# Two layers of cross-attention and feed-forward on one core: DMA order and chunk splits of the key and value phase, and folded keys ahead of the base layer's last tile

## The chip, the cores and the metric

The kernel runs on one core of one Trainium2 chip. The metric is the device time of one execution in microseconds, taken as the median of several runs.

## The reference, cut to what matters

`x` is 4 x 256 x 512, `ctx` is 4 x 64 x 512, all in fp32. Layer 0 attends to 320 keys (the 64 of the context and the 256 of the layer's own input), layer 1 to the 64 of the context alone. Both have 32 heads of 128.

```python
x = x + L0_xattn(layernorm(x), ctx, Wq, Wk, Wv, Wo)      # 4 KV heads, 320 keys
x = x + L0_ffn(layernorm(x))    # x @ W_base.T + b_base + routed LoRA (8 experts, rank 16, top 2)
x = x + L1_xattn(layernorm(x), ctx, Wq, bq, Wkv, bkv, Wo, bo)   # 8 KV heads, 64 keys
x = x + L1_ffn(layernorm(x))    # ternary gate, up, down weights
```

## The kernel before

All engines are written out by hand in one block each, and they meet at semaphores. A product of fp32 operands is made of three matmuls (`product`, L1763 to L1767): every operand is split into a high part, which ScalarE (ACT) writes with a copy, and a low part, which VectorE (DVE) writes with a subtraction (value minus high part). So nearly every step is: PE fills a PSUM bank, ACT takes the high part from it, DVE the low part, and then PE, or a store, uses the pair. The program has these stages:

1. **Keys and values**, 48 blocks (`kv_blocks`). The weights come in twelve chunks of 512 KB into three raw places (`kvw_raw`, the tensor `prob`); `chunk_in(c)` loads chunk c when the chunk three before it begins, and `split_after` says after which block ACT and DVE split chunk c. For block n PE makes one product sum into one of four PSUM banks, ACT copies it to `kv_val` (`block_out`, L880 or L883) and writes the high part to one of four staging places (L887), after the store of block n - 4 out of that place has landed; DVE writes the low part (L1275), and SP stores the pair to DRAM (`store`, L445 to L457). PE may start block n when block n - 4 has been copied out (`kv_bank`). Blocks 0 to 15 are mostly keys with 512 columns; from block 16 on a block has 256 columns and twelve matmuls. Blocks 44 to 47 are made inside the first steps of attention.
2. In between, SP issues in one queue, in program order: the loads of constants (`const_loads`) and of the first `wo` rows (`load_wo(0)`), both when chunk 4 starts, at block 16; the keys of layer 0's first group (`load_k`, after blocks 20, 22, 24 and 26) and its values (`load_v`, after blocks 31, 34, 37 and 40). GpSimd (POOL) splits the first `wq` and `wo` rows as soon as they land (L682 to L694).
3. **Layer 0's attention**, 64 steps, bound by PE.
4. **Router, base layer and LoRA** (`router_lora`, `base`, `lora`): eight token tiles of 128. `base(tt)` is 13 matmuls and `lora(tt)` three more into one of four banks (4 to 7); DVE adds each bank to `xres` (L1490). Per two tiles DVE then makes the layer norm's sums (L1292, L1295), ACT the root (`ln_std`, L894), DVE the normalised rows (`ln_apply`, L1316); PE transposes them (`ln_T`, L1806), ACT and DVE split the transposes (`ln_hi`, L910; `ln_lo`, L1323).
5. **Layer 1's attention** (`folded`), 32 steps of a KV head and batch. The query weights are folded into the keys: step t multiplies K by one head's rows of `wqT` (four products, so twelve matmuls of 256 columns), ACT and DVE split the result (L1083, L1555). Four steps later PE multiplies the normalised input by these folded keys (scores) and makes the folded values, V times `wo`; two steps after that it makes the output. For each step POOL splits a `wq` row (L752 to L763, four instructions), and for two steps in four a `wo` row (L771, L773). Scores of step 4 wait for the keys of steps 0 to 3 and for half of the transposes; `values` waits for V1, which SP loads at step 6 (L596, L598), and for the `wo` split.
6. Layer 1's feed-forward network.

In PE's program the last tiles of the base layer and the first keys stand in this order: `base(6)`, `lora(6)`, `ln_T(2, 1)`, `base(7)`, `lora(7)`, keys 0, `ln_T(2, 2)`, keys 1, `ln_T(2, 3)`, keys 2, keys 3, scores of step 4. Keys 0 and 2 go to banks 4 and 5, keys 1 and 3 to banks 6 and 7. ACT has, after the roots: `ln_hi` of tiles 0 and 1, the last root, the load of the table for exp (L859), `ln_hi` of tiles 2 to 5, then the keys.

## Time and profile before

| | us |
|---|---|
| median of 3 runs (lowest, highest) | 1369.71 (1367.53, 1371.1) |
| the profiled execution's own time | 1367.06 |
| its span, first to last instruction | 1365.3 |
| PE matmul busy | 1321.0 (97%) |
| DVE busy | 906.0 (66%) |
| ACT busy | 734.3 (54%) |
| POOL busy | 633.0 (46%) |

The mean granted clock of PE is 0.994 of full speed. The page gives the busy tenths of PE in 40 slices of 34 us: 9 in 34 of them, 7 in the first and in the 25th, and 8 in the third, the 23rd, the 34th and the 35th. Matmuls overlap, so a busy PE says only that it did not stand idle; what it waited for is found in the timeline, where a row has its start, its length, and in brackets the idle time ahead of it with the instruction that ended it.

### The profile page before, as it was taken

The page shows a single profiled execution, that of the slowest core. Times are in us where ns is not written, and L with a number is a line of the kernel's source. Part 1 is how long each engine was busy: PE and PEld are TensorE (multiplying, and loading weights), DVE is VectorE, ACT ScalarE, POOL GpSimd, SP SyncE. Part 2 cuts the span into 40 slices and gives each one's busy share as a digit, 9 for nine tenths or more (in the row PEclk, how much of TensorE's full clock was granted, in tenths as well). Part 3 has the DMA queues.
Part 4 walks back from the last instruction along what each step waited for, and adds up shares of the span by engine and source line. Part 5 has one row for each costly group of instructions (what it writes and reads, how often), then busy time and mean ns, then how long its engine had stood idle before and what let it go on. Part 6 is the DMA issues. An engine that isn't in the chain of part 4 may idle for free. (4 is left out here: it accounts for less than half of the span.)

```text
span 1365.3 us, 24787 instructions
## 1 busy us (share of the span) xinstructions
PE 1321.0 (97%) x7320; PEld 1149.5 (84%) x7320; DVE 906.0 (66%) x1910; ACT 734.3 (54%) x1990; POOL 633.0 (46%) x944
## 2 busy tenths in 40 slices
PE   7989999999999999999999897999999998899999
PEld 6889888888888888888888687999999986688887
DVE  6436666666666666666666766777877777776675
ACT  6556545554554545455445334777777776644541
POOL 2204554445545445544454114866666522455442
PEclk9999999999999999999999999999999999999999
DMA  7783101211012101121000102322222110121101
GB/s 245 239 254 120 32 24 39 67 42 31 31 33 71 35 31 31 33 86 35 15 15 0 51 28 74 90 82 82 75 79 81 58 47 32 55 70 47 46 31 62
DMA packets 73277, 88.60 MB, mean 65 GB/s; under 512 B 14210, under 2 KB 44930, under 8 KB 73092
## 3 DMA queue, kind: packets, MB, share of 16 engines
q1 hardware_dynamic: 73220, 87.91, 20.5%
q8 instruction: 28, 0.46, 0.1%
q14 instruction: 29, 0.24, 0.1%
HBM read 71.10 MB, written 16.78 MB: 64 GB/s over the span
## 5 line engine op out<-in xcount | busy, mean ns | idle before, releaser
L1765 PE MATMUL bank<-arena 128*128 128x512 f32 (+2 forms) x1024 | 371.9, 363 | 6.3 <-issue 2.4
L1767 PE MATMUL bank<-arena 128*128 128x512 f32 (+2 forms) x1024 | 366.3, 358 | 0.0
L1766 PE MATMUL bank<-arena 128*128 128x512 f32 (+2 forms) x1024 | 365.5, 357 | 0.0
L1371 DVE TENSOR_REDUCE negmax<-bank 128x1 f32<-128x320 f32 x256 | 125.8, 491 | 215.4 <-PE bank L1767 215.4
L974 ACT ACTIVATE arena<-bank 128x384 fp32r<-128x384 f32 x256 | 126.1, 493 | 239.3 <-PE bank L1869 239.0
L1765 PEld LDWEIGHTS bank<-arena 128*128 128x128 f32 x1024 | 193.5, 189 | 44.3 <-issue 6.5
L711 POOL TENSOR_SCALAR prob<-prob,rinv 128x64 f32<-128x64 f32 x256 | 81.6, 319 | 321.0 <-DVE rinv L1402 321.0
L1766 PEld LDWEIGHTS bank<-arena 128*128 128x128 f32 x1024 | 193.7, 189 | 34.8
L1767 PEld LDWEIGHTS bank<-arena 128*128 128x128 f32 x1024 | 193.4, 189 | 26.3
L1765 PE MATMUL bank<-xnT_hi,arena 128*128 128x512 f32 x392 | 164.8, 420 | 6.0 <-DVE kv_val L1624 2.5
L1394 DVE TENSOR_TENSOR arena<-bank,arena 128x384 fp32r<-128x384 f32 x256 | 141.0, 551 | 23.9 <-ACT arena L974 23.9
L715 POOL TENSOR_SCALAR prob<-prob,rinv 128x320 f32<-128x320 f32 x256 | 136.6, 533 | 43.2 <-POOL prob L711 43.2
L1767 PE MATMUL bank<-xnT_lo,arena 128*128 128x512 f32 x392 | 154.7, 395 | 0.0
L1766 PE MATMUL bank<-xnT_hi,arena 128*128 128x512 f32 x392 | 154.6, 394 | 0.0
L982 ACT ACTIVATE prob<-bank,negmax 128x320 f32<-128x320 f32 x256 | 134.0, 523 | 3.7 <-DVE negmax L1371 3.6
L1869 PE MATMUL bank<-ident,prob 128*128 128x128 f32 x768 | 125.0, 271 | 0.0
L1765 PE MATMUL bank<-arena,xnT_hi 128*128 128x256 f32 (+1 forms) x384 | 114.6, 298 | 8.3 <-ACT kv_val L883 5.4
L1766 PE MATMUL bank<-arena,xnT_lo 128*128 128x256 f32 (+1 forms) x384 | 113.8, 296 | 0.0
L1767 PE MATMUL bank<-arena,xnT_hi 128*128 128x256 f32 (+1 forms) x384 | 113.8, 296 | 0.0
L1050 ACT ACTIVATE prob<-bank,negmax 128x64 f32<-128x64 f32 x256 | 76.5, 324 | 49.9 <-DVE negmax L1504 49.6
L1869 PEld LDWEIGHTS bank<-ident,prob 128*128 128x128 f32 x768 | 99.6, 141 | 1.8
L1064 ACT ACTIVATE arena<-bank 64x512 fp32r<-64x512 f32 x128 | 76.0, 594 | 29.8 <-PE bank L1767 27.5
(201 smaller groups left out, 2620.0 us busy)
## 6 DMA issues: line engine op xcount, KB each, us to landing
wo_raw<-wo SPq DMA_DIRECT2D x24, 512.0 KB, 3.5
wq_wide<-wq1T SPq DMA_DIRECT2D x32, 256.5 KB, 2.7
wq_wide<-wq SPq DMA_DIRECT2D x32, 256.0 KB, 2.7
vscr<-arena SPq DMA_DIRECT2D x24, 256.0 KB, 3.3
arena<-kscr SPq DMA_DIRECT2D x24, 256.0 KB, 3.4
kscr<-arena SPq DMA_DIRECT2D x8, 512.0 KB, 3.0
arena<-vscr SPq DMA_DIRECT2D x16, 256.0 KB, 3.2
kv_val<-wo SPq DMA_DIRECT2D x8, 512.0 KB, 3.6
```

The costliest lines, as they stand in the source:

```text
L711: pool.tensor_scalar(prob[:, r, keys:keys + S2], prob[:, r, keys - S2:keys], rinv[:, r, 0:1], 1.0, ALU.mult, ALU.mult).then_inc(a.norm, 1)
L715: pool.tensor_scalar(prob[:, r, 0:keys], prob[:, r, 0:keys], rinv[:, r, 0:1], 1.0, ALU.mult, ALU.mult).then_inc(a.norm, 1)
L974: act.activation(PT[:, 0, (k - 3) % 2, 0:nkt, u * P:(u + 1) * P], psT[u % 2][:, 0:nkt * P].rearrange("p (t q) -> p t q", t=nkt), ACT.Copy) ...
L982: act.activation(prob[:, r, 0:keys], psS[u % 2][:, 0:keys], ACT.Exp, bias=negmax[:, r, 0:1], accum_out=rowsum[:, r, 0:1]).then_inc(a.exp, 1)
L1050: act.activation(prob1[:, r, to * S2:to * S2 + S2], psS[u][:, h * S2:h * S2 + S2], ACT.Exp, bias=negmax[:, r, h:h + 1], accum_out=rowsum[: ...
L1064: act.activation(vw_place(0, k, hh, half), vw_banks(s)[hh][S2 * half:S2 * half + S2, :], ACT.Copy).then_inc(a.vw_hi, 1)
L1371: dve.tensor_reduce(negmax[:, r, 0:1], psS[u % 2][:, 0:keys], AX, ALU.max, negate=True).then_inc(a.negmax, 1)
L1394: dve.tensor_tensor(PT[:, 1, (k - 3) % 2, 0:nkt, cols], psT[u % 2][:, 0:nkt * P].rearrange("p (t q) -> p t q", t=nkt), PT[:, 0, (k - 3) % ...
L1765: pe.matmul(dst, wT[0], mv_[0], start=first, stop=False)
L1766: pe.matmul(dst, wT[1], mv_[0], start=False, stop=False)
L1767: return pe.matmul(dst, wT[0], mv_[1], start=False, stop=last)
L1869: last = pe.transpose(psT[u % 2][:, kt * P:(kt + 1) * P], prob[:, r, kt * P:(kt + 1) * P], ident[:])
```

## The change

Part one, in the key and value phase: the constants are loaded at block 8 instead of 16, `load_wo(0)` at block 12 instead of 16, the four `load_k` after blocks 14, 15, 17 and 19 instead of 20, 22, 24 and 26; and chunks 8 and 9 are split after blocks 32 and 36 instead of 28 and 30.

Part two, between the base layer and layer 1's attention: PE makes the keys of step 0, the transposes `ln_T(2, 2)` and the keys of step 1 before `base(7)`; keys 1 go to banks 0 and 1. The keys of steps 2 and 3 and `ln_T(2, 3)` follow `lora(7)`. ACT and DVE are reordered to match, ACT's table load goes behind the last `ln_hi`, SP loads V1 at step 1 and the first `wo` rows at steps 2 and 3, and POOL splits the first `wo` row at the beginning of step 4 instead of its end and does the first normalisation in step 5 ahead of the second `wo` split.

```diff
         def kw_banks(t, known):
+            if known and t in (1, 3):
+                return bank[0:2] if t == 1 else bank[6:8], B
             if known and t < B:
-                return (psKW if t % 2 == 0 else [bank[6], bank[7]]), 2
+                return psKW, 2
...
-        split_after = {4: 12, 5: 13, 6: 16, 7: 18, 8: 28, 9: 30, 10: 40, 11: 42}
+        split_after = {4: 12, 5: 13, 6: 16, 7: 18, 8: 32, 9: 36, 10: 40, 11: 42}
...
-                if c == 4:
+                if n == 8:
                     const_loads()
+                if n == 12:
                     load_wo(0)
...
-                if n in (20, 22, 24, 26):
-                    if n == 20:
+                if n in (14, 15, 17, 19):
+                    if n == 14:
                         for r in range(4):
                             sp.wait_ge(kv_stored[r], stored(blocks_through(1), r))
-                    load_k(0, n // 2 - 10)
+                    load_k(0, (14, 15, 17, 19).index(n))
...
-                    if k % B < 2 and (not known or 1 <= g <= KV1):
-                        if known and t == B:
-                            sp.wait_ge(f0_split, 3)
-                        if known and t == B + 1:
-                            sp.wait_ge(f0_hwT, 2)
+                    if known and t in (2, 3):
+                        sp.wait_ge(*((f0_split, 3) if t == 2 else (f0_hwT, 2)))
+                        sp.dma_start(wo_place[t - 2][:], wo_rows[0, t - 2]).then_inc(a.wo_in[t - 2], 16)
+                    if k % B < 2 and (not known or 2 <= g <= KV1):
...
-                    if k % B == 2 and (not known or 1 <= g <= KV1):
+                    if k % B == 2 and (not known or 2 <= g <= KV1) or known and t == 1:
+                        if known and t == 1:
+                            g = 1
...
+                    if known and t == B:
+                        pool.wait_ge(f0_sum, NT)
+                        split_wo(t, 0, 0)
...
+                    if known and t == B + 1:
+                        norms(0, 0)
+                    if k % B < 2 and (not known or t > B and 0 <= g < KV1):
+                        split_wo(t, g, k % B)
...
             ln_hi(2, 0)
-            ln_std(2, 3)
-            load_table(ACT.Exp)
             ln_hi(2, 1)
-            ln_hi(2, 2)
...
+                keys_hi(0, 0)
+                ln_hi(2, 2)
+                keys_hi(1, 1)
+                ln_std(2, 3)
+                keys_hi(2, 2)
+                keys_hi(3, 3)
+                ln_hi(2, 3)
+                load_table(ACT.Exp)
...
+            add_f0(6)
+            ln_lo(2, 1)
+            keys_lo(0, 0)
             ln_lo(2, 2)
+            keys_lo(1, 1)
+            add_f0(7)
+            ln_stats(2, 3)
+            ln_apply(2, 3)
+            keys_lo(2, 2)
+            keys_lo(3, 3)
+            ln_lo(2, 3)
...
                 lora(tt)
                 if tt in (5, 6):
                     ln_T(2, tt - 5)
+                if tt == 6:
+                    pe.wait_ge(f0_added, 6)
+                    keys_out(0, 0)
+                    ln_T(2, 2)
+                    pe.wait_ge(ln_lo_done, 2 * NT + 4)
+                    keys_out(0, 1)
...
+                keys_out(0, 2)
+                keys_out(0, 3)
+                ln_T(2, 3)
+                for t in range(B, UNROLL):
                     step(0, t)
...
-            pe.wait_ge(f0_added, NT - 2)
             folded()
```

`keys_hi`, `keys_lo`, `keys_out` and `split_wo` hold the code that stood inside the steps before; `keys_out(0, 3)` waits for all eight sums of the base layer (`f0_added`), as keys 1 did before.

The change moves instructions on several queues. On SP, around chunk 7 (the load of `prob` from `wv`, L412 before and L414 after), before the change:

```order
L445 DMA kscr<-arena 256x1x512 [waits kv_split] x6
L412 DMA prob<-wv 128x1024 [waits kvw_split]
L431 DMA gs_sb<-gs 128x14
L431 DMA us_sb<-us 128x14
L433 DMA bb_bc<-bb 1x512
L433 DMA bb_bc<-bo 1x512
L434 DMA rl_raw<-rl 128x544
L436 DMA wq_wide<-wq 128x512 x2
L470 DMA wo_raw<-wo 128x2x512
L449 DMA kscr<-arena 256x1x256 [waits kv_split] x2
L412 DMA prob<-wkv 128x1024 [waits kvw_split]
```

The same place in the changed kernel, from block 12's store on:

```order
L447 DMA kscr<-arena 256x1x512 [waits kv_split] x3
L477 DMA arena<-kscr 128x2x256 [waits kv_stored2,kv_stored3,kv_stored1,kv_stored0]
L478 DMA arena<-kcscr 128x2x64
L447 DMA kscr<-arena 256x1x512 [waits kv_split]
L477 DMA arena<-kscr 128x2x256
L478 DMA arena<-kcscr 128x2x64
L414 DMA prob<-wv 128x1024 [waits kvw_split]
L451 DMA kscr<-arena 256x1x256 [waits kv_split] x2
L477 DMA arena<-kscr 128x2x256
L478 DMA arena<-kcscr 128x2x64
L414 DMA prob<-wkv 128x1024 [waits kvw_split]
L455 DMA vscr<-arena 128x2x256 [waits kv_split] x2
```

The constants and `wo` have gone ahead of block 13's store, three pairs of key loads stand around chunk 7 and before chunk 8, and the stores of blocks 16 and 17 (L449, L451) follow chunk 7 directly.

On DVE, the end of the base layer before the change, from the sums of tiles 6 and 7 (L1490) to the last low parts of the keys of step 1 (L1555):

```order
L1490 TENSOR_TENSOR xres<-bank,xres 128x512 [waits f0_sum] x2
L1292 BN_STATS bn<-xres 128x6 [waits f0_added] x2
L1295 BN_AGGR mv<-bn 128x2 [waits ln_stats] x2
L1323 TENSOR_TENSOR xnT_lo<-bank,xnT_hi 128x4x128 [waits ln_hi] x2
L1302 RECIPROCAL rstd<-std 128x2 [waits ln_std]
L1316 TENSOR_SCALAR xn<-xres,mv,rstd 128x511 [waits ln_T,ln_rstd]
L1316 TENSOR_SCALAR xn<-xres,mv,rstd 128x511 [waits ln_T]
L1323 TENSOR_TENSOR xnT_lo<-bank,xnT_hi 128x4x128 [waits ln_hi] x2
L1555 TENSOR_TENSOR arena<-bank,arena 128x2x256 [waits a1_kw_hi] x4
L1323 TENSOR_TENSOR xnT_lo<-bank,xnT_hi 128x4x128 [waits ln_hi] x2
```

And in the changed kernel (L1511 are the sums of tile 6 and of tile 7, L1344 the low parts of the transposes, L1517 those of the keys):

```order
L1511 TENSOR_TENSOR xres<-bank,xres 128x512 [waits f0_sum]
L1344 TENSOR_TENSOR xnT_lo<-bank,xnT_hi 128x4x128 [waits ln_hi] x2
L1517 TENSOR_TENSOR arena<-bank,arena 128x2x256 [waits a1_kw_hi] x2
L1344 TENSOR_TENSOR xnT_lo<-bank,xnT_hi 128x4x128 [waits ln_hi] x2
L1517 TENSOR_TENSOR arena<-bank,arena 128x2x256 [waits a1_kw_hi] x2
L1511 TENSOR_TENSOR xres<-bank,xres 128x512 [waits f0_sum]
L1313 BN_STATS bn<-xres 128x6 [waits f0_added] x2
L1316 BN_AGGR mv<-bn 128x2 [waits ln_stats] x2
L1323 RECIPROCAL rstd<-std 128x2 [waits ln_std]
L1337 TENSOR_SCALAR xn<-xres,mv,rstd 128x511 [waits ln_T,ln_rstd]
L1337 TENSOR_SCALAR xn<-xres,mv,rstd 128x511 [waits ln_T]
L1517 TENSOR_TENSOR arena<-bank,arena 128x2x256 [waits a1_kw_hi] x4
```

The low parts of keys 0 and 1 and of four transposes now stand ahead of tile 7's sum, and behind its normalised rows only the keys of steps 2 and 3 are left.

## Rows read from the trace of the kernel before

**Rows 1.** Timeline of PE, 64 to 100 us: start, duration, engine, line, operation, idle before.
```profile
64.83 0.38 PE L1765 MATMUL bank<-arena,xnT_hi 128*128 128x256 f32 x1 [1.36 <-ACT kv_val L883]
...
68.54 0.39 PE L1765 MATMUL bank<-arena,cT_hi 128*128 128x256 f32 x1 [0.58 <-ACT kv_val L883]
...
80.20 0.28 PE L1767 MATMUL bank<-arena,xnT_hi 128*128 128x256 f32 x1
84.53 0.39 PE L1765 MATMUL bank<-arena,xnT_hi 128*128 128x256 f32 x1 [4.05 <-ACT kv_val L883]
...
99.09 0.40 PE L1765 MATMUL bank<-xnT_hi,arena 128*128 128x512 f32 x1
```

**Rows 2.** Timeline of ACT, 64 to 85 us.
```profile
64.09 0.42 ACT L887 ACTIVATE arena<-kv_val 128x256 fp32r<-128x256 f32 x1 [4.44 <-DMA kscr<-arena]
...
68.10 0.38 ACT L883 ACTIVATE kv_val<-bank 128x256 f32<-128x256 f32 x1 [0.97 <-DVE arena L1275]
...
83.15 1.06 ACT L865 ACTIVATE arena<-prob 128x1024 fp32r<-128x1024 f32 x1 [4.68 <-DMA prob<-wkv]
```

**Rows 3.** Timeline of SP, whose rows are DMA issues, 52 to 60 us.
```profile
53.13 0.61 SPq L412 DMA_DIRECT2D prob<-wv  x1
...
57.64 1.22 SPq L449 DMA_DIRECT2D kscr<-arena  x2
```

**Rows 4.** Timeline of DVE and of POOL, 64 to 68 us.
```profile
65.38 2.96 DVE L1275 TENSOR_TENSOR arena<-kv_val,arena 128x256 fp32r<-128x256 f32 x2
...
64.14 1.04 POOL L692 TENSOR_SCALAR arena<-wo_raw 128x1024 fp32r<-128x1024 f32 x1
65.27 2.46 POOL L694 TENSOR_TENSOR arena<-wo_raw,arena 128x1024 fp32r<-128x1024 f32 x1
```

**Rows 5.** Windows: from:to, length, busy us (count) by engine, PE clock, DMA share, GB/s.
```profile
54.00:99.00 45.00, 39.00 (x307) 38.27 (x307) 18.05 (x29) 22.41 (x55) 7.27 (x6) 0.96 0.88 272
90.00:99.00 9.00, 9.00 (x78) 9.00 (x77) 3.11 (x6) 5.27 (x13) 0.00 (x0) 1.00 0.95 278
```

**Rows 6.** DMA issues, 50 to 60 us: KB each, us to landing.
```profile
vscr<-arena SPq DMA_DIRECT2D x1, 256.0 KB, 7.1
```

**Rows 7.** Timeline of PE, 826 to 866 us.
```profile
826.32 1.03 PE L1806 MATMUL bank<-ident,xn 128*128 128x128 f32 x8
827.11 0.48 PE L1957 MATMUL bank<-brow,ones_r 128*128 128x512 f32 x1
...
830.83 0.28 PE L1765 MATMUL bank<-arena 128*128 128x256 f32 x1
...
832.27 1.04 PE L1806 MATMUL bank<-ident,xn 128*128 128x128 f32 x8
...
838.64 1.33 PE L1806 MATMUL bank<-ident,xn 128*128 128x128 f32 x8 [3.91 <-DVE xnT_lo L1323]
...
845.77 0.39 PE L1765 MATMUL bank<-arena,xnT_hi 128*128 128x256 f32 x1 [1.42 <-DVE arena L1555]
...
852.23 0.47 PE L1765 MATMUL bank<-arena 128*128 128x512 f32 x1 [1.89 <-DMA arena<-vscr]
...
865.33 0.47 PE L1765 MATMUL bank<-arena,cT_hi 128*128 128x512 f32 x1 [0.48 <-DVE arena L1522]
```

**Rows 8.** Timeline of DVE and of ACT, 831 to 842 us.
```profile
831.03 0.69 DVE L1490 TENSOR_TENSOR xres<-bank,xres 128x512 f32<-128x512 f32 x1 [3.13 <-PE bank L1767]
...
836.89 1.00 DVE L1316 TENSOR_SCALAR xn<-xres,mv,rstd 128x511 f32<-128x511 f32 x2
...
839.01 2.48 DVE L1555 TENSOR_TENSOR arena<-bank,arena 128x512 fp32r<-128x512 f32 x4
...
833.17 0.29 ACT L894 ACTIVATE std<-mv,eps 128x2 f32<-128x2 f32 x1 [7.80 <-DVE mv L1295]
```

**Rows 9.** Timeline of POOL, 832 to 840 us.
```profile
832.57 1.04 POOL L752 TENSOR_TENSOR wq_wide<-wq_wide 128x511 f32<-128x511 f32 x1 [40.06 <-issue]
...
838.45 1.29 POOL L763 TENSOR_TENSOR arena<-wq_wide,arena 128x512 fp32r<-128x512 f32 x1
```

**Rows 10.** Windows, 850 to 860 us: columns as in rows 5.
```profile
850.00:860.00 10.00, 8.11 (x50) 7.55 (x50) 5.25 (x10) 6.61 (x29) 9.14 (x11) 0.83 0.15 40
```

More of the change, by code:

```diff
@@ L732, in folded, with norms, split_wo @@
                 wo_place = (wo_raw, kv_val)
+                def norms(s, ks):
+                    for u in range(2):
+                        r = 2 * (ks % 4) + u
+                        pool.wait_ge(a.rinv, 2 * s + u + 1)
+                        settled(pool)
+                        grid = prob1[:, r, :].rearrange("p (h k) -> p h k", h=GH)
+                        pool.tensor_tensor(grid, grid, rinv[:, r, :].unsqueeze(2).to_broadcast([P, GH, S2]),
+                                           ALU.mult).then_inc(a.norm, 1)
+                def split_wo(t, g, j):
+                    pool.wait_ge(a.wo_in[j], 16 * (g + 1))
+                    wait(pool, a.vw, 2 * t - 10)
+                    settled(pool)
+                    pool.tensor_scalar(wo1s[:, 0, j], wo_place[j][:], 1.0, 1.0, ALU.mult, ALU.mult).then_inc(a.wo_hi[j], 1)
+                    pool.wait_ge(a.wo_hi[j], g + 1)
+                    pool.tensor_tensor(wo1s[:, 1, j], wo_place[j][:], wo1s[:, 0, j], ALU.subtract).then_inc(a.wo_split[j], 1)
                 def step(i, k):
@@ L1065, in values_hi, with keys_hi @@
                                            ACT.Copy).then_inc(a.vw_hi, 1)
+                def keys_hi(t, k):
+                    for m in range(2):
+                        act.wait_ge(a.kw, 2 * t + m + 1)
+                        act.activation(kw_place(0, k, m),
+                                       kw_banks(t, isinstance(t, int))[0][m][:].rearrange("p (d b k) -> p d b k", d=2, b=B),
+                                       ACT.Copy).then_inc(a.kw_hi, 1)
                 def step(i, k):
@@ L1552, in step @@
                     if live(t):
-                        for m in range(2):
-                            dve.wait_ge(a.kw_hi, 2 * t + m + 1)
-                            dve.tensor_tensor(kw_place(1, k, m), kw_banks(t, known)[0][m][:].rearrange("p (d b k) -> p d b k", d=2, b=B),
-                                              kw_place(0, k, m), ALU.subtract).then_inc(a.kw_lo, 1)
+                        keys_lo(t, k)
                     if live(v):
@@ L1561, in step @@
                             values_lo(i, k, hh)
-                for t in range(UNROLL):
+                for t in range(B, UNROLL):
                     step(0, t)
-                    if t == 1:
-                        ln_lo(2, 3)
                 with dve.Fori(1, STEPS1 // UNROLL) as i:
@@ L1976, in _, with keys_out @@
                     last.then_inc(f0_hwT, 1)
+            def keys_out(i, k):
+                t = UNROLL * i + k
+                a, known = a1, isinstance(t, int)
+                pe.wait_ge(a.wq_split[k % 2], 4 * i + k // 2 + 1)
+                if k % B == 0:
+                    pe.wait_ge(a.k_in[k // B % 2], 16 * (i + 1))
+                for m in range(2):
+                    banks, ago = kw_banks(t, known)
+                    if known and t == 3 and m == 0:
+                        pe.wait_ge(f0_added, NT)
+                    wait(pe, a.kw_lo, 2 * t + (m + 1 - 2 * ago))
+                    for d in range(2):
+                        dd = 2 * m + d
+                        last = product(banks[m][:, d * B * S2:(d + 1) * B * S2],
+                                       hl(wqT, k % 2, slice(dd * P, dd * P + P)), hl(K1, k // B % 2, slice(0, B * S2)),
+                                       True, True)
+                    last.then_inc(a.kw, 1)
             for tt in range(NT):
@@ L2072, in step @@
                     if live(t):
-                        pe.wait_ge(a.wq_split[k % 2], 4 * i + k // 2 + 1)
-                        if b == 0:
-                            pe.wait_ge(a.k_in[k // B % 2], 16 * (i + 1))
-                        for m in range(2):
-                            banks, ago = kw_banks(t, known)
-                            if known and t == 1 and m == 0:
-                                pe.wait_ge(f0_added, NT)
-                            wait(pe, a.kw_lo, 2 * t + (m + 1 - 2 * ago))
-                            for d in range(2):
-                                dd = 2 * m + d
-                                last = product(banks[m][:, d * B * S2:(d + 1) * B * S2],
-                                               hl(wqT, k % 2, slice(dd * P, dd * P + P)), hl(K1, k // B % 2, slice(0, B * S2)),
-                                               True, True)
-                            last.then_inc(a.kw, 1)
+                        keys_out(i, k)
                     if live(v):
@@ L2092, in step @@
                         values(i, k)
-                for t in range(UNROLL):
+                keys_out(0, 2)
+                keys_out(0, 3)
+                ln_T(2, 3)
+                for t in range(B, UNROLL):
                     step(0, t)
-                    if t < 2:
-                        ln_T(2, t + 2)
                 with pe.Fori(1, STEPS1 // UNROLL) as i:
```

48 lines of the change are left out of this document (18 added, 30 removed).

## The prediction

> **What bounds the kernel now.** I read the page first: PE is busy for 97% of the span, so time can only come from the few places where it stands idle or runs slowly, and its slices show them: the third (68 to 102 us) in the key and value phase, the 23rd and the 25th (819 to 853 us) at the end of the base layer. The view of PE's waits and then its timeline give the cause in each place. In the key and value phase PE stood idle three times, for 1.36, 0.58 and 4.05 us, each time for an eviction by ACT [rows 1]. ACT was late because it stood still itself: 4.44 us for a store to land, and 4.68 us for a weight chunk [rows 2]. At the end of the base layer PE waited 3.91 us for low parts of the transposes, 1.42 us for low parts of the keys, 1.89 us for the load of V1 and 0.48 us for the folded values [rows 7]. The change goes at both places. Between and behind them, in the two attention loops, PE's timeline shows hardly an idle row, so what PE saves should move everything behind it forward.
>
> **Part one: key and value phase.** Three edits, one gap each.
> - *Chunk 9.* ACT splits it after block 30 and stands 4.68 us for its load [rows 2]; four banks later PE stops. Split after block 36, the load has six more blocks to land in. A block takes 1.47 us: 80.20 - 68.54 = 11.66 us for the 95 steps between the first and last of 96 matmuls, times 12 [rows 1]. Six blocks are 8.8 us against the 4.68: the wait goes. PE needs chunk 9 only at block 42. From the last matmul's start at 80.20 to 84.53 is 4.33 us, of which a matmul's own step is 0.12: 4.2 us gained. Chunk 8, moved from 28 to 32, has nobody waiting for it.
> - *Constants.* SP issued chunk 7 at 53.13 and the stores of blocks 16 and 17 only at 57.64 [rows 3], since the constants and `wo` stood between. Block 20's high part needed that first store (the 4.44 us [rows 2]) and PE lost 1.36, with the overlap of the last matmul 1.5 us. Now the stores follow chunk 7 directly, but chunk 7 itself has two key loads ahead of it. An issue takes about 0.6 us [rows 3], so one pair costs 1.2: chunk 7 goes out near 54.3 and the stores near 55, some 2.6 us earlier than before. The wait was 1.36 at the PE, so it goes.
> - *POOL.* The subtraction of block 21 on DVE, two rows of 2.96 us together where the other one is far shorter, lies under POOL's 2.46 us subtraction for `wo` [rows 4]; ACT waited 0.97 us for it [rows 2] and PE 0.58, with the overlap 0.7 us. The `wo` load now lands some ten us earlier, among blocks of 512 columns that leave DVE mostly idle. The subtractions begin 0.11 us apart [rows 4] and DVE's ends late with POOL's, so I take the delay to move with POOL's work and count the 0.7; if the two only met by chance, it is 0.
> - *Clock.* After the 4.05 us PE ran for a while at the lower of its two clock levels: the nine blocks from 84.53 to 99.09 took 14.56 us, at 1.47 each they would be 13.2 [rows 1]. That is 1.3 us, and goes with the gap.
>
> Sum: 4.2 + 1.5 + 0.7 + 1.3 = 7.7 us. Against it stands the DMA queue. From 54 to 99 us it moved 272 GB/s, 12.2 MB, at 0.88 share, and from 90 to 99 us, with the new kernel's mix, 278 GB/s at 0.95, so about 293 at the most [rows 5]. The router's constants, `wq` and `wo` (272 + 512 + 512 KB by their shapes) and two pairs of key loads (320 KB each) leave the stretch, 1.9 MB; 10.3 MB remain for 45 - 7.7 = 37.3 us, that is 276 GB/s, 94% of what the rows show. At 94% landings grow, and block 19's eviction, behind the split of chunk 7, has little left. I take 1.0 us of new waits. Below: 0, four PSUM banks hide it. Above: 4, as much as the worst wait of a chunk now [rows 1]. The Trainium skill (DMA: Bandwidth & Descriptors, Specifications) puts the HBM limit of a core at about 358 GB/s; by it nearly a quarter of the queue would be spare, the new waits would be nothing and part one 7.7 us, an estimate that the 0.95 share at 278 GB/s speaks against. **Part one: -6.7 us, from -7.7 to -3.7.**
>
> **Part two: the end of the base layer.** The keys and transposes that were behind tile 7 now stand before it, and nothing is added. What sets the start of the scores of step 4 is first PE. `ln_T(2, 1)` starts at 826.32, a pair of transposes takes 0.79 us (to 827.11), `base(7)` and `lora(7)` 3.72 (827.11 to 830.83), keys of a step 1.44 (830.83 to 832.27) [rows 7]. In the new order: keys 0 end at 828.6, transposes 829.3, keys 1 at 830.8, tile 7 at 834.5, 3.7 later than now. From there DVE's tail decides: sum of tile 7 at 834.7 (now 831.03); the root 2.14 us later (831.03 to 833.17), 836.8; 0.29 for it and some 0.2 for the reciprocal; 1.00 for the rows; then the low parts of keys 2 and 3, 2.48 [rows 8]: 840.8. Low parts of keys 0 and 1 and of four transposes lie before, under `base(7)`, and ACT's table load lies behind. The scores start at about 840.9 instead of 845.77 [rows 7]: **4.9 us earlier**. PE is idle some 2 us before that.
>
> POOL must keep up: two `wq` splits take from 832.57 to 839.74, 3.6 each [rows 9], and begin 0.3 us after keys 0, at 828.9, so keys 3 have theirs at 836.0, when PE gets there (835.9). Then `wo`, a copy of 1.04 and a subtraction of 2.46 us [rows 4], to 839.5, and the split for keys 4 to 843.1; the scores end at about 843.8. The margin is 0.7 us.
>
> The next two steps: from the scores at 845.77 to the first output at 865.33 [rows 7], 19.6 us, ACT and DVE follow PE through exps, keys and values. In it lie the 1.89 us for V1, which is now loaded at step 1, long before, and a stretch at the lower clock, mean 0.83 over 10 us, so 3.4 us at half speed: 1.7 us lost [rows 7, 10]. These 3.6 us go on PE, but ACT and DVE have work of their own between two steps; none of it to all of it reaches the end. I take 2.2: the output's wait, now 0.48, should grow to about 2 us, since ACT and DVE come later than PE. What is late next is then the folded values of step 1 (L1522 now).
>
> The clock: PE fell to the lower level in the wake of the 4.05, 3.91 and 1.89 us gaps [rows 1, 7, 10]. The new kernel has two gaps of about 2 us. I charge one stretch of 1.7 us; between none and two. **Part two: 4.9 + 2.2 - 1.7 = -5.4 us, from -8.5 (all 3.6, no stretch) to -1.5 (none of it, two stretches).**
>
> **Sum.** -6.7 - 5.4 = -12.1 us. The profiled execution took 1367.06 us, so 1355.0. It lies 2.65 us under the median of the runs, 1369.71; the forecast for the median is **1357.6 us**, 0.9% less. Nothing else changes its cost: no instruction is added, the loops of both attentions are the same, and the loads moved on SP in front of layer 1's attention come at a time when the queue is nearly empty.
>
> **The rivals.**
> 1. *The DMA queue becomes the bound of the key and value phase.* The chunk's wait is replaced by waits for stores. For it: the share of 0.95 [rows 5] and the 94%. Against: PE had no idle row from 84.53 to 99.09 at that share [rows 1]. Then part one gives 2 us instead of 6.7: 1357.6 + 4.7 = 1362.3.
> 2. *The tail eats part two.* POOL's `wo` split comes ahead of the `wq` split for keys 4, and if it starts late, keys 4 wait for it. Or ACT, which now stands at the last root with the keys of step 2 behind it, holds the scores. Part two then gives nothing: 1363.0. Against: 0.7 us of margin, and DVE's tail above already has ACT's wait in it.
> 3. *Slower: the staging ring.* The key loads go ahead of chunks 7 and 8 and of the stores of blocks 16 to 19; if stores land late for good, every ring of four blocks waits. A ring needs the two copies and the subtraction (0.4 each [rows 2]), an issue of 0.6 and the landing; four blocks are 5.9 us, so landings above 4.1 us cost. From block 18 to 41 there are six rings, and PE's lead of three banks forgives 4.4 us once. At the 7.1 us that one store took behind the constants [rows 6], 6 x 3.0 - 4.4 = 13.6 us would be lost, more than part one gives: 1369.7 + 13.6 - 7.7 - 5.4 = 1370.2. It decides for slower by over 0.3% from landings of 7.7 us on average; at 8.5 us the kernel would take 1378.6. Against: the bytes need only 276 GB/s, so landings like that can't last.
> 4. *No change.* Both places are followed by a wait that takes up what came earlier. Against: the attention loop has no idle PE row worth naming.
>
> **How the numbers follow.** Forecast, both parts within their bounds: 0.66. Rival 1: 0.14, rival 2: 0.11, rival 3: 0.05, rival 4: 0.04. The range goes from the two good ends, 1369.7 - 7.7 - 8.5 = 1353.5, somewhat lower for the spread of the runs shown, 1352.5, up to rivals 1 and 2, 1363.5. What a measurement can tell here from no change is about 0.3%, 4.1 us: faster means under 1365.6. Forecast, rival 2 and most of rival 1 lie there: 0.88; within 0.3%: rival 4 and the rest of rival 1, with half of rival 3: 0.09; slower: 0.03.
>
> **What would show it.** Right: no ACT row that waits over 1 us for chunk 9; PE's waits for ACT's evictions before 95 us under 1.5 us together; attention starts near 92.5 us (now 99.09). In the second place, scores of step 4 about 6 us after the sum of tile 7 (now 14.7), a PE gap of about 2 us ahead of them, no wait for V1, and a wait of about 2 us at the first output; the end 12 us earlier. Wrong: PE gaps for evictions of more than 3 us, a landing above 6 us in the middle of the phase, or scores of step 4 more than 10 us after the sum of tile 7.

## The result and the profile after

The changed kernel takes **1364.29 us** (median of 11 runs, 1361.62 to 1366.24) against 1369.71 (11 runs, 1367.53 to 1371.10). The ratio is 0.9964, 95% interval 0.9957 to 0.9972: 4.9 us less, between 3.8 and 5.9. 12.1 less were forecast. The sign is right, the size is under half of that, and the time lies above the upper end of the range, 1363.5.

The two profiled executions differ by less, 1363.6 against 1365.3 us of span, and have to be cut in three before they can be read. Two marks, both rows of PE's timeline, do that: the fourth group of `ident,xn` transposes of the start (30.07 before, 34.11 after) and `ln_T(2, 1)` at the end of the base layer (826.32 [rows 7] and 825.82).

| stretch | before | after | difference | forecast |
|---|---|---|---|---|
| A: start to the fourth transposes | 30.07 | 34.11 | +4.04 | 0 |
| B: from there to `ln_T(2, 1)`: key and value phase, base attention | 796.25 | 791.71 | -4.54 | -6.7 |
| C: from there to the end of the span | 538.98 | 537.78 | -1.20 | -5.4 |

A is code that the change does not touch; it is dealt with below. B and C are where the two parts act, and both fell short. One profile's B has a scatter, which the later kernels show: in five profiles with the old key and value phase B is 794.97 to 798.82 (mean 796.63), in four with the changed one 791.39 to 794.47 (mean 792.33). The means differ by 4.3, much as the two profiles do.

**Key and value phase.** PE's timeline of the kernel after, 64 to 99 us (start, duration, what; in brackets the idle time before and who ended it):

```profile
66.69 0.39 PE L1803 MATMUL bank<-arena,xnT_hi 128*128 128x256 f32 x1 [2.25 <-ACT kv_val L898]
...
98.51 0.40 PE L1803 MATMUL bank<-xnT_hi,arena 128*128 128x512 f32 x1
```

The three gaps of before, 1.36, 0.58 and 4.05 us [rows 1], are gone, and one new gap stands in their place. Attention starts at 98.51, 94.5 with the 4.04 us of A taken off, where 92.5 was forecast. ACT's timeline after names its cause, and one row of ACT before, which I had not taken up, shows that it was half there already:

```profile
65.31 1.06 ACT L880 ACTIVATE arena<-prob 128x1024 fp32r<-128x1024 f32 x1 [5.76 <-DMA prob<-wv]
```

```profile
57.59 1.06 ACT L865 ACTIVATE arena<-prob 128x1024 fp32r<-128x1024 f32 x1 [1.89 <-DMA prob<-wv]
```

`prob<-wv` is chunk 7. Before, ACT waited 1.89 us for it and PE's banks hid that. SP's timeline after shows why it comes so late now; POOL's and DVE's timelines show what stood ahead of the store at 57.62:

```profile
55.49 0.58 SPq L477 DMA_DIRECT2D arena<-kscr  x1
56.12 0.78 SPq L478 DMA_DIRECT2D arena<-kcscr  x1
57.62 0.56 SPq L447 DMA_DIRECT2D kscr<-arena  x1
58.22 0.62 SPq L477 DMA_DIRECT2D arena<-kscr  x1
58.88 0.87 SPq L478 DMA_DIRECT2D arena<-kcscr  x1
59.80 0.65 SPq L414 DMA_DIRECT2D prob<-wv  x1
```

```profile
54.32 2.72 POOL L698 TENSOR_TENSOR arena<-wo_raw,arena 128x1024 fp32r<-128x1024 f32 x1
```

```profile
55.70 2.23 DVE L1296 TENSOR_TENSOR arena<-kv_val,arena 128x512 fp32r<-128x512 f32 x2 [0.92 <-ACT arena L902]
```

Two pairs of key loads are issued ahead of chunk 7, not one, and SP stands 0.7 us between them for the store of a block whose low part lay under POOL's `wo` subtraction. The second of the two low parts in that DVE row has 256 columns, though the row carries the shape of the first; the first, of the block that the store takes out, took 1.90 us, where another of its shape took 0.69. Take the 4.04 us of A off, and chunk 7 goes out at 55.8, 1.5 later than the 54.3 forecast; its load then took 5.5 us. Behind the gap PE ran at the lower clock for a while. A window after (from:to, length, busy us and count of PE, PEld, DVE, ACT, POOL, then the granted clock, DMA share, GB/s):

```profile
68.00:72.00 4.00, 4.00 (x24) 4.00 (x23) 1.57 (x4) 2.56 (x7) 0.00 (x0) 0.57 0.88 280
```

24 matmuls in place of the 36 of the next four us, at a clock of 1.00: 12 x 4/36 = 1.3 us more. Gap and clock together are 3.6 us, against the 1.0 charged.

**End of the base layer.** PE's timeline after, 825 to 863 us:

```profile
825.82 1.03 PE L1844 MATMUL bank<-ident,xn 128*128 128x128 f32 x8
...
839.27 0.82 PE L1844 MATMUL bank<-ident,xn 128*128 128x128 f32 x4 [2.05 <-DVE xn L1337]
...
842.83 0.58 PE L1803 MATMUL bank<-arena,xnT_hi 128*128 128x256 f32 x1 [1.27 <-DVE arena L1517]
...
862.18 0.47 PE L1803 MATMUL bank<-arena,cT_hi 128*128 128x512 f32 x1 [2.36 <-DVE arena L1565]
```

V1's wait is gone, as forecast, and the first output waits 2.36 us ("about 2"). But the scores of step 4 start 17.01 us after `ln_T(2, 1)` instead of 19.45: 2.4 earlier, not 4.9. They start 8.55 us after the sum of tile 7, where about 6 was forecast. DVE's and POOL's timelines hold the difference:

```profile
834.28 0.69 DVE L1511 TENSOR_TENSOR xres<-bank,xres 128x512 f32<-128x512 f32 x1 [2.10 <-PE bank L1805]
...
836.95 3.44 DVE L1337 TENSOR_SCALAR xn<-xres,mv,rstd 128x511 f32<-128x511 f32 x2
840.31 2.47 DVE L1517 TENSOR_TENSOR arena<-bank,arena 128x512 fp32r<-128x512 f32 x4
```

```profile
836.57 2.36 POOL L755 TENSOR_TENSOR arena<-wo_raw,arena 128x1024 fp32r<-128x1024 f32 x1
838.88 1.22 POOL L771 TENSOR_TENSOR wq_wide<-wq_wide 128x511 f32<-128x511 f32 x1
```

The two rows of the last tile are normalized in 3.44 us; before they took 1.00 [rows 8]. The view of the tile `xn`, 834 to 842 us, gives each one's duration in ns (min/median/max):

```profile
L1337 DVE TENSOR_SCALAR xn<-xres,mv,rstd x2: 1254/1758/2262, 836.9 to 839.1; 128x511 f32<-128x511 f32 x2
```

2262 ns from 836.95 is 839.21, just behind the end of POOL's `wo` subtraction at 838.93; the second, 1254 ns, ends 0.3 us behind POOL's next operation. The keys' low parts, which read PSUM and one SBUF tile, ran beside POOL's work undisturbed: 2.47 us for four, 2.48 before [rows 8]. Later, 862 to 870 us, PE ran partly at the lower level behind the 2.36 us gap, and the way from the first output to the end is 1.45 us longer than before (501.42 against 499.97).

```profile
862.00:870.00 8.00, 7.82 (x36) 6.96 (x37) 4.97 (x11) 5.14 (x21) 4.17 (x6) 0.79 0.37 121
```

That last stretch is this profile's own. Six other kernels below have the same end of the base layer, and there the loss stands earlier: the scores start 17.01 to 17.03 us after `ln_T(2, 1)`, as here, but the first output comes 20.11 to 20.13 us after them (19.35 here, 19.56 before), with a granted clock of 0.69 to 0.73 from 17 to 27 us behind `ln_T(2, 1)`; then the clock is 1.00, and from the first output to the end they take as long as before, 499.9 to 500.1. Their C is 537.0 to 537.2.

### The profile page after: what moved, and what is told of

Read it like the earlier page. It is cut to its first block and busy times, and to the rows that moved or that the text cites. A ratio compares the mean times of both kernels' runs of the same rounds, so it can differ in the third digit from the quotient of the medians.

```text
span 1363.6 us, 24786 instructions
## 1 busy us (share of the span) xinstructions
PE 1323.0 (97%) x7320; PEld 1152.7 (85%) x7320; DVE 910.2 (67%) x1910; ACT 733.9 (54%) x1990; POOL 633.9 (46%) x944
```

## The experiments

Fifteen kernels ran, each against the kernel before on the same chip, on three chips in all. Medians of the kernel before in the four sets were 1369.86, 1368.75, 1368.84 and 1369.72, so the ratio is what compares kernels. A, B and C are the stretches above, from the one profiled execution of each, which can lie off its kernel's median: that of combined took 1360.05 us, 4.9 over it, that of chunk7_early 1.8 over it.

| kernel | median us (runs) | ratio [95%] | A | B | C |
|---|---|---|---|---|---|
| after | 1364.29 (11) | 0.9964 [0.9957, 0.9972] | 34.11 | 791.71 | 537.78 |
| part_one | 1365.97 (7) | 0.9971 [0.9960, 0.9982] | 32.82 | 791.76 | 539.02 |
| part_two | 1368.33 (12) | 0.9992 [0.9983, 1.0001] | 32.23 | 794.97 | 537.20 |
| loadk_late | 1363.33 (5) | 0.9954 [0.9941, 0.9966] | 32.05 | 791.95 | 537.20 |
| wo_pieces | 1359.97 (5) | 0.9924 [0.9911, 0.9937] | 30.00 | 792.47 | 534.43 |
| chunk7_early | 1363.30 (6) | 0.9951 [0.9936, 0.9966] | 32.81 | 793.40 | 537.09 |
| start_pieces | 1362.37 (5) | 0.9955 [0.9942, 0.9968] | 30.44 | 791.39 | 537.17 |
| part_two_pieces | 1365.70 (9) | 0.9972 [0.9962, 0.9981] | 32.17 | 795.73 | 534.30 |
| combined | 1355.15 (4) | 0.9896 [0.9882, 0.9911] | 30.83 | 793.39 | 534.08 |
| chunks_early | 1360.24 (6) | 0.9944 [0.9929, 0.9959] | 32.18 | 789.35 | 537.07 |
| combined_11 | 1355.02 (5) | 0.9901 [0.9887, 0.9915] | 30.57 | 788.87 | 535.66 |
| before_pieces | 1369.67 (12) | 1.0005 [0.9996, 1.0013] | 32.93 | 797.38 | 539.19 |
| wo_behind | 1361.23 (6) | 0.9943 [0.9929, 0.9957] | 31.98 | 794.47 | 532.55 |
| kv_wo_pieces | 1361.69 (5) | 0.9945 [0.9932, 0.9959] | 32.74 | 789.74 | 537.02 |
| chunks_start_behind | 1356.21 (4) | 0.9903 [0.9888, 0.9918] | 30.65 | 787.73 | 535.52 |
| before_start | 1368.90 (11) | 0.9991 [0.9982, 1.0000] | 30.65 | 798.82 | 539.13 |

**part_one and part_two.** Each half of the change alone.

```diff
 part_one, on the kernel before
-split_after = {..., 8: 28, 9: 30, ...}
+split_after = {..., 8: 32, 9: 36, ...}
-if c == 4: const_loads(); load_wo(0)
+if n == 8: const_loads()
+if n == 12: load_wo(0)
-if n in (20, 22, 24, 26): ... load_k
+if n in (14, 15, 17, 19): ... load_k
 part_two: the change with these lines as before
```

> The kernel before with the key and value phase's half of the change alone: the order of SP's issues and the splits of chunks 8 and 9. As predicted (minus 6.7): about 1363.0 us. Theory now: the new wait of ScalarE for chunk 7 (5.76 us in the profile after) and the half clock behind it give back about 3 of the 7.7, so minus 3 to minus 4.5, 1365.2 to 1366.7 us. Rival: the phase gives nothing, because what its start lost in the profile after belongs to the change: 1369 us or more.

> The kernel before with the base layer's end alone changed: folded keys 0 to 3 and the transposes ahead of the last tile, the earlier value load, POOL's order. As predicted (minus 5.4): about 1364.3 us. Theory now: VectorE's two normalizations of the last tile stand still while GpSimd subtracts for wo (1254 and 2262 ns in the profile after, 540 and 547 before), which takes back some 2.3 us, and the wait of 2.36 before the first out with half clock behind it takes most of the rest: minus 0.5 to minus 2, 1367.7 to 1369.2 us. Rival: the parts are not additive, and this one alone gives over 4 us.

0.9971 and 0.9992 are 4.0 and 1.1 us; together 5.1, against 4.9 for the change. Within their intervals the parts add. Part one repeats the gap (2.37 us, for chunk 7) and part two the held normalizations (1255 and 2276 ns). Both theories hold; part two's interval touches 1, so alone it can't be told from no change.

**loadk_late.** The key loads behind chunk 7.

```diff
-if n in (14, 15, 17, 19):
+if n in (16, 17, 18, 19):
```

> The changed kernel with the four key loads issued after the stores of blocks 16 to 19 rather than 14, 15, 17 and 19, so that chunk 7 is issued ahead of the first of them. Theory: two pairs of issues of some 1.4 us each no longer stand ahead of chunk 7, which is issued 1.4 to 2.9 us earlier than the 59.80 us of the profile after (by its own clock); ScalarE's wait for it falls from 5.76 to 3 to 4 us, the matmul gap of 2.2 us near 66 us closes, and the time is 1.5 to 4 us under the changed kernel's: 1360.3 to 1362.8 us. Rival: chunk 7 is held by the store of block 15, which waits for VectorE, and the issue order is not what holds it: within 0.7 us of the changed kernel, 1363.6 to 1365.0.

ACT's wait fell to 3.96 us, as the theory says; PE's gap fell to 1.14 and did not close, the time to 1363.33 only, between theory and rival, and a new gap of 1.22 us stands at 103.50. By the ratio it is 1.4 us under the change, within the intervals. The order on SP does hold chunk 7; shortening that wait alone gives less than it was thought to.

**wo_pieces.** The first `wo` subtraction of POOL in each of two places, the key and value phase and the folded layer, in four pieces (the code of the first place, cut; the other is alike).

```diff
-pool.tensor_tensor(wo[:, 1, par], wo_raw[:], wo[:, 0, par], subtract)
+for z in range(2):
+    for x in range(2):
+        w4 = slice(256 * x, 256 * x + 256)
+        pool.tensor_tensor(wo[:, 1, par, z, w4], wo_raw[:, z, w4], wo[:, 0, par, z, w4], subtract)
```

> The changed kernel with GpSimd's two first wo subtractions (key and value phase, and the start of the folded layer) each done in four instructions of 128x256 in place of one of 128x1024. Theory: VectorE stands still for the rest of one GpSimd instruction, so pieces of some 0.65 us hold it for at most that: the last tile's two normalizations take at most 1.2 us each (2262 and 1254 ns after), the scores of step 4 start 1 to 2.3 us earlier than 842.83, and the low half of block 15 (2.23 for two after) ends some 1 us earlier: 1 to 3.5 us under the changed kernel, 1360.8 to 1363.3 us. Rival: the two engines share a rate, whatever the size of the instructions: the normalizations take as long, and the time stays within 0.7 us of the changed kernel's.

It gave more than the theory's range, 1359.97. POOL does the same work in 3.16 us instead of 2.36 and DVE's two normalizations fall to 653 and 945 ns. The tile view, 832 to 836 us, and PE's timeline of this kernel at the scores of step 4:

```profile
L1353 DVE TENSOR_SCALAR xn<-xres,mv,rstd x2: 653/799/945, 833.6 to 834.2; 128x511 f32<-128x511 f32 x2
```

```profile
837.57 0.39 PE L1819 MATMUL bank<-arena,xnT_hi 128*128 128x256 f32 x1 [1.73 <-DVE arena L1533]
```

The scores start 15.10 us after `ln_T(2, 1)` (822.47) instead of 17.01. So it is no shared rate: POOL's undivided subtraction was not slowed (2.36 us), and DVE waited for the rest of one POOL instruction. The Trainium skill (SBUF — State Buffer, Who interferes with whom) has a lock of that kind for VectorE instructions in a mode that uses both of VectorE's SBUF port pairs: the second pair is GpSimd's too, and whichever issues first keeps it for its whole instruction, while the other blocks. The traces agree with that: 2262 ns up to the end of a subtraction of 2.36 us, and at most 945 ns beside pieces. That the normalization runs in such a mode is inferred from its being held; no run here shows it by itself.

**part_two_pieces and wo_behind.** The hold at the base layer's end taken away in two ways: pieces on part two alone, and, on the whole change, `wo` in one piece behind the query weights of step 4.

```diff
 wo_behind
-    if known and t == B:
-        pool.wait_ge(f0_sum, NT)
-        split_wo(t, 0, 0)
     if not known or t < STEPS1:
 ...
+    if known and t == B:
+        pool.wait_ge(f0_sum, NT)
+        split_wo(t, 0, 0)
     if known and t == B + 1:
```

> The second part of the change alone (1368.33 us, 1.5 under the kernel before), with GpSimd's first wo subtraction of the folded layer in four pieces. Theory: the hold on the last tile's normalizations is the term that the prediction lacked; without it the part gives 1.9 to 3.4 us more, 1365 to 1366.5 us, or 3.4 to 4.9 under the kernel before, against the 5.4 predicted. Rival: what the pieces gave in the changed kernel came from the key and value phase or from a luckier start: 1367.5 us or more.

> The changed kernel with GpSimd's first wo subtraction of the folded layer behind the query weights of step 4 rather than ahead of them, in one piece of 2.4 us. Theory: the last tile's normalizations then meet GpSimd's shorter operations (1.04, 0.62 and 1.30 us) and take 0.54 to 1.3 us each in place of 2262 and 1254 ns; the subtraction falls beside VectorE's lows that read PSUM and holds nothing: scores 1.5 to 2.3 us earlier, 1361 to 1363 us. Rival: wo then comes late for the first value weights, or the hold falls on the keys' lows: 1363.5 us or more.

Both theories hold. Pieces bring part two from 0.9992 to 0.9972, 2.7 us. wo_behind, with POOL's operation as long as ever, only elsewhere, has its normalizations at 548 and 846 ns and 0.9943, 2.9 us under the change; the intervals touch. POOL's subtraction (841.11, 2.40 us) now lies beside two lows that read PSUM, and these take 1.27 us as ever. PE's timeline has the scores 14.88 us after `ln_T(2, 1)` (826.45):

```profile
841.33 0.39 PE L1803 MATMUL bank<-arena,xnT_hi 128*128 128x256 f32 x1 [1.73 <-DVE arena L1517]
```

The start of the scores is the cleanest measure of the hold. It is 17.01 to 17.03 us after `ln_T(2, 1)` in the seven profiles with `wo` ahead in one piece, the change among them; 15.09 to 15.11 in the four with pieces; 14.87 and 14.88 in the two with `wo` behind. The hold costs 1.9 to 2.2 us there, and without it the scores come 4.3 to 4.6 us earlier than before, against the 4.9 forecast.

**before_pieces.** The same pieces in the kernel before.

> The kernel before with GpSimd's two first wo subtractions in pieces, and no part of the change. Theory: the hold is paid only where a VectorE operation that it stops lies on the path; at the base layer's end of the kernel before, wo is subtracted 10 us after the last normalization, beside operations that read PSUM and were not held, so pieces give nothing there; in the key and value phase they take away some of the three lows that stood 3.81 us at 64.53, 0.5 to 2 us: 1366.8 to 1369.3 us. Rival: the pieces are faster wherever they stand, as they were in the changed kernel: 1365.5 us or less.

1.0005: nothing, less even than the theory said. In its profile the second of the gaps of before, 0.58 us, is gone, and the wait for chunk 9 behind it is 4.26 us instead of 4.05. A hold costs where the held operation lies on the path, and no later wait takes it up.

**chunk7_early and chunks_early.** One issue, then two, moved ahead of the stores.

```diff
-if c is not None and 1 <= c < len(chunks) - 3:
+if c is not None and 1 <= c < len(chunks) - 3 and c not in (4, 8):
     chunk_in(c + 3)
+if n in (13, 37):
+    chunk_in(7 if n == 13 else 11)
```

(chunk7_early: c != 4 and n == 13 alone.)

> The changed kernel with one issue moved: SyncE issues the load of chunk 7 ahead of the store of block 13, where its slot is free (chunk 4 was split after block 12), rather than ahead of the store of block 16. Theory: what ate the first part's gain is that chunk 7 stood behind the stores of 13 to 15 and two pairs of key loads; issued some 6 us earlier (near 53 on the clock of the profile after, 59.80 there), ScalarE's wait of 5.76 us falls under 1 us, the matmul gap of 2.2 us near 66 us and the half clock behind it go, and the time is 2 to 4 us under the changed kernel's: 1360.3 to 1362.3 us. Rival: the phase is bound by what its queue moves, the key and value loads land no earlier, the wait goes to a later chunk or to the first scores, and the time stays within 0.7 us of the changed kernel's.

> The changed kernel with two issues moved: chunk 7 ahead of the store of block 13 (alone: 1363.30 us, with no matmul wait left between 33 and 100 us, and a new one of 3.05 us for chunk 11 at 104.86) and chunk 11 ahead of the store of block 37, after its slot was freed behind block 32. Theory: SyncE's order is what takes the first part's gain, a chunk at a time; with both ahead of the stores the wait for chunk 11 (5.92 us on ScalarE) goes, and the time is 2 to 4 us under the changed kernel's: 1360.3 to 1362.3 us. Rival: the queue has no more to give, another load (values, keys or a store's slot) is late by as much: within 1 us of the 1363.3.

Chunk 7 alone: 1363.30 is 1 us under the change by the medians and 1.8 by the ratios, within the intervals; it lies between theory and rival, and the wait moved on to a later chunk, as the rival said (in the phase itself one gap of 0.45 us was left, at 71.09). ACT waited 5.92 us for chunk 11, and PE 3.05 at 104.86.

With both early the largest gap left in the phase is 1.06 us (69.52), B is 789.35, 6.9 under before, and the median 1360.24, at the fast end of the theory's range. By the ratio it is 2.7 us under the change, with intervals that just overlap. Against chunk7_early the ratios differ by 1.0 us only, within the intervals, so what chunk 11 gives by itself is not settled; but B is 787.73 to 789.35 in all three profiles with both chunks early.

**start_pieces and before_start.** POOL's three chunk subtractions at the start in pieces of 256 columns, on the change and on the kernel before.

> The changed kernel with GpSimd's three subtractions of weight chunks 1 to 3 at the start each done in four instructions of 128x256 in place of one of 128x1024. In four of six profiles so far VectorE's low half of a 128x256 block near 18 us takes 2.6 us rather than 0.42 (17.98 in the profile after), and all that follows is some 3 us late; in the two others it came ahead of GpSimd and was not held. Theory: which engine comes first is chance, and pieces take the chance away: that row is under 1.1 us in every profile, the first 30 us hold over 20.1 us of matmuls, and the median is 1 to 3 us under the changed kernel's: 1361.3 to 1363.3 us. Rival: the late start comes from the loads and not from the hold: within 0.7 us.

> The kernel before with the start's three chunk subtractions of GpSimd in pieces. Theory: the hold near 18 us is paid in most runs of the kernel before too (its profile was one of those that escaped it, 2.6 us under the median), so the pieces give 1 to 3 us: 1365.8 to 1368 us, and the fourth group of transposes starts before 31 us. Rival: the late start comes from the loads: 1368.3 to 1370 us.

A is 30.4 to 30.8 us in all five kernels with these pieces. Without them it was over 31.9 in ten profiles out of twelve, all ten with the same two rows near 18 us; after:

```profile
17.98 2.57 DVE L1296 TENSOR_TENSOR arena<-kv_val,arena 128x256 fp32r<-128x256 f32 x1
```

```profile
17.85 2.41 POOL L676 TENSOR_TENSOR arena<-prob,arena 128x1024 fp32r<-128x1024 f32 x1 [3.84 <-ACT arena L880]
```

The other two are the kernel before and wo_pieces, with 30.07 and 30.00: in the kernel before, DVE's low at 17.45 took 0.42 us, and POOL's subtraction beside it 2.77 instead of 2.4. There too POOL's row starts first, by 0.13 us, as in the change, so the low did not come ahead of GpSimd, as I had expected; the start times do not tell which engine is stopped. But the times barely moved: on the change the median is inside the theory's range, and by the ratio it is 0.9955 against 0.9964, within the intervals, and on the kernel before 1368.90 lies in the rival's range: 1 to 3 us were expected, and 0.8 came by the medians, 1.2 by the ratio (0.9991). The late start is real and most of it isn't paid at the end: in the five profiles with the old key and value phase, A + B is 826.3 to 830.3 and longest where A is 32.93 and 30.65. What takes it up was not tried.

**kv_wo_pieces.** The pieces of the key and value phase's `wo` alone.

> The changed kernel with GpSimd's first wo subtraction of the key and value phase alone in pieces. Both wo subtractions in pieces gave 5.5 us by the ratios; at the base layer's end alone they gave 2.7 on the second part. Theory: the 2.7 is the hold's whole price, and the rest was a luckier start in those five runs; from the fourth group of transposes on, the profile's key and value phase is no shorter than that of the changed kernel, and the time is within 1.2 us of it: 1363.1 to 1365.5 us. Rival: the hold on the low half of block 15 and on chunk 6's split costs the rest: 1360.5 to 1362.5 us.

The rival holds: 1361.69. SP issues chunk 7 0.5 us sooner against the fourth transposes, ACT's wait is 5.04, and PE's gap

```profile
64.61 0.39 PE L1811 MATMUL bank<-arena,xnT_hi 128*128 128x256 f32 x1 [1.54 <-ACT kv_val L906]
```

is followed by a granted clock of 1.00 (64 to 72 us), where the change's 2.25 us gap was followed by 0.57. 0.7 of gap and 1.3 of clock are the 2.0 us by which B is shorter. But wo_pieces, with the same pieces, does not repeat this: there chunk 7 goes out 0.4 us later than in the change against the fourth transposes, ACT waits 6.46 us for it, PE's gap is 2.96 with a clock of 0.57 behind it, and B is 792.47. What both share is that SP no longer stands for block 15's store. So the gain of kv_wo_pieces rests on its times; where it comes from is not shown.

**combined, combined_11 and chunks_start_behind.** All pieces with chunk 7 early; with chunk 11 early too; and both chunks early, the start's pieces, and wo_behind's order.

> The changed kernel with all three: the wo subtractions and the start's chunk subtractions of GpSimd in pieces of 128x256, and chunk 7 issued ahead of the store of block 13. Theory: the terms add: 4.3 (measured for the pieces of wo), 2 to 4 for chunk 7 and 0 to 2 for the start: 1355 to 1358 us. Rival: the key and value phase is bound by its queue, so that chunk 7 and the start give nothing: 1359.3 to 1360.6 us.

> The kernel with pieces at all three places and chunk 7 early (1355.15 us), with chunk 11 ahead of the store of block 37 as well. Theory: the wait of 2.18 us at 102.06 goes, 1 to 2.5 us faster: 1352.6 to 1354.2 us. Rival: another load takes its place, 1354.5 to 1356 us.

> The changed kernel with the best of each place: chunks 7 and 11 issued early, the start's subtractions in pieces, and wo of the folded layer in one piece behind the query weights of step 4. Theory: from the transposes of tile 2 to the end the profile of that order took 532.6 us, against 534.1 to 535.7 with wo in pieces ahead; with the rest as in the fastest kernel so far, 0 to 2 us under its 1355.02: 1353.0 to 1355.0 us. Rival: the order's gain was one profile's chance of the clock: 1355.3 to 1357 us.

0.9896, 0.9901 and 0.9903 are one result: 13 to 14 us under the kernel before, 1.0%, and 8 to 9 under the change. Combined hit its range; the other two missed theirs and lie in their rivals', since neither chunk 11 nor the order added anything there that four or five runs could tell. For the order the profiles show what differs: from 10 to 44 us behind `ln_T(2, 1)` the granted clock was 1.00 throughout in wo_behind and 0.83 to 0.95 by stretches in chunks_start_behind, whose C is 3.0 us longer, although the scores start equally early (14.88 and 14.87).

## Why the prediction was right in sign and wrong in size

**Part one, forecast -6.7, came out at -4.0 (-4.5 in B).**
- Chunk 9's wait, the constants' wait and the clock behind them: right. No ACT row waits for chunk 9, and the gaps of [rows 1] are gone.
- "One pair costs 1.2: chunk 7 goes out near 54.3": wrong. Two pairs stand ahead, as the list of SP's issues under the change has it, and a store between them is late. I had also not looked at what chunk 7 had to spare: ACT already waited 1.89 us for it.
- "The delay moves with POOL's work ... among blocks that leave DVE mostly idle": wrong, though [rows 4] showed it. The hold met the low part that the next store needed. Its price is about 2.6 us by kv_wo_pieces' ratio (the intervals just overlap), 2.0 in B; that it works through chunk 7 is argued, since wo_pieces has the larger gap without that hold. Nor would the 0.7 us for the old hold have been saved by itself: before_pieces took that gap away and gained nothing.
- "1.0 us of new waits": the term that failed. It was 2.25 us of gap and 1.3 of clock. The 0 to 4 that I allowed contain it, but the reason given for the 1.0, the bytes per second of the queue, was not what decided, and "about 293 at the most" was too low: in chunks_start_behind the queue moved 325 GB/s from 76 to 90 us, with no gap on PE. One chunk was late for its place in SP's order, and with chunks 7 and 11 issued early B gains 6.9 us with every byte still moved, about the 6.7 that were forecast; by the ratio, less part two's 1.1, it is 6.6. In chunks_start_behind, where PE's timeline has no gap from 35 to 112 us, it gains 8.5.

**Part two, forecast -5.4, came out at -1.1 (-1.2 in C).**
- The order on PE, POOL's start (828.43, forecast 828.9), tile 7's sum, the root and the lows' 2.48 us: right, each to within 0.5 us.
- "1.00 for the rows": the step that failed, by 2.44 us (3.44 measured). It was read from a kernel in which POOL did something else at that moment. My own list had `wo`'s subtraction end at 839.5, over the very rows that I let run from 837.3 to 838.3. With the hold gone, C is 534.1 to 535.7 us with pieces and 532.6 or 535.5 with the other order: 3.3 to 6.4 under before, around the 5.4. The scores themselves start 4.3 to 4.6 us earlier in all six of these profiles; what spreads is the stretch behind them, where the granted clock differs.
- Of the 3.6 us behind the scores I took 2.2 and charged 1.7 for the clock, 0.5 gained net. Measured were 0.2 gained from scores to first output and 1.45 lost behind it, 1.2 lost net. In the six other profiles 0.55 to 0.57 was lost before the first output, and nothing behind it. So V1's wait did go, but none of it reached the end. The sizes lie inside the bounds given, at their bad end.

**The rivals.** The first gave the right place (the phase's gain eaten by new waits), with the queue's bytes as the cause, which chunks_early speaks against. The second named POOL's `wo` ahead of the query weights, but priced it as keys that come late; it was DVE that was stopped, and keys 4 were on time. Third and fourth did not happen.

Not settled: why the gap for chunk 7 is 2.25 us in the change's profile and 3.62 in that of wo_behind, whose key and value phase is the same code (B 794.47), and why the start's late runs cost so little. For the first there is a lead: in wo_behind POOL's `wo` subtraction came at 50.28 and held a chunk's split (3.43 us, 1.23 otherwise) instead of block 15's low part. That this made the gap longer is not shown.

## What to carry to other kernels

When an operation is moved on GpSimd, list what VectorE does in the same microseconds, and which of those read two SBUF tiles or write SBUF from SBUF: each can stand for the rest of GpSimd's instruction, so put the long ones beside VectorE's PSUM work or cut them in pieces. When issues are reordered on one queue, look for every load that an engine waits for already, however well that wait is hidden, and count everything that passes ahead of it. And set a forecast against marks inside the profile, since a start that varies by 4 us hides a part of that size; where the same code stands in several profiles, read the mark in all of them before giving a cause for one.

## What the runs showed of the hardware

- A VectorE operation of 540 ns took 2262 ns beside a GpSimd subtraction of 2.36 us, and 653 to 945 beside the same work in four instructions (3.16 us in all). VectorE's subtractions from PSUM were not held: 1.27 us for two beside GpSimd's 2.40 us subtraction in wo_behind, and 1.28 for two in the kernel before.
- Which of the two is stopped varies from profile to profile. Of twelve profiles with unchanged start code, ten had VectorE held for over 2 us near 18 us, and two had not, though GpSimd's row starts 0.12 to 0.14 us ahead of VectorE's in all.
- PE's clock fell to the lower level behind gaps of 2.25 and 3.62 us in the key and value phase (0.57 in the four us from 68, and 0.50), and stayed at 1.00 behind one of 1.54. The length of a gap does not decide it: behind one of 2.37 us at the first output the clock stayed at 1.00 in chunk7_early, and behind one of 2.36 it was 0.79 in the change.
